# Moving projection units, fill matmuls and gathers at the boundary between two batches of a transformer layer pair

**Profiler page.** One profiled execution on the slowest core, in us unless ns is written; L12 is line 12 of the kernel. 1 busy time (PEld: TensorE's weight loads), 2 busy tenths in 40 slices (PEclk: granted clock), 3 DMA queues, 4 the chain that ended last, 5 costly groups with the idle time before them and its releaser, 6 DMA issues.

```text
span 1792.5 us, 31303 instructions
## 1 busy us (share of the span) xinstructions
PE 1620.8 (90%) x10698; PEld 974.8 (54%) x10698; DVE 1351.2 (75%) x2629; ACT 876.3 (49%) x1294; POOL 255.1 (14%) x255
## 2 busy tenths in 40 slices
PE   5978999993899998999999989999997999999795
PEld 2757899992443336654433656543345654333563
DVE  3675655533689977978999688689978878996685
ACT  1313444450357783343778525157782344778412
POOL 0143223213100212010012020000203010000120
PEclk8988999997889999988999999589998989999997
DMA  3127887873322200031231000312300031210000
GB/s 131 50 70 228 258 252 244 255 229 119 53 37 38 67 26 1 1 69 28 38 73 37 1 1 19 69 28 38 78 14 1 1 77 30 37 27 2 1 0 24
DMA packets 80203, 123.34 MB, mean 69 GB/s; under 512 B 13529, under 2 KB 55770, under 8 KB 80042
## 3 DMA queue, kind: packets, MB, share of 16 engines
q1 hardware_dynamic: 70666, 93.46, 20.1%
q0 software_dynamic: 9376, 27.80, 5.4%
HBM read 76.84 MB, written 18.61 MB: 53 GB/s over the span
## 4 chain that ended last, share of the span: by engine, by line
PE 75%; DVE 13%; issue 4%; ACT 4%; DMA 2%; POOL 1%; SPq 1%; DVEq 0%; ACTq 0%; POOLq 0%
PE PS L1041 15%; PE PS L998 13%; PE PS L923 7%; PE PS L1151 7%; PE PS L911 6%; PE PS L1028 6%; PE PS L1161 4%; PE PS L968 3%; PE PS L982 3%; DVE MX L1561 3%; PE PS L1050 2%; ACT Pb L730 2%; PE PS L861 2%; PE PS L1110 1%; PE PS L1187 1%
## 5 line engine op out<-in xcount | busy, mean ns | idle before, releaser
L1561 DVE TENSOR_REDUCE MX<-PS 128x1 f32<-128x512 f32 x1024 | 637.9, 684 | 64.1 <-PE PS L998 61.7
L730 ACT ACTIVATE Pb<-PS 128x1024 f32<-128x1024 f32 x512 | 511.1, 1026 | 172.1 <-PE PS L1028 171.8
L998 PE MATMUL PS<-Ks,Qs 48*128 48x512 f32 x1024 | 394.3, 482 | 14.9 <-DVE Kl L1515 6.8
L1028 PE MATMUL PS<-Qs,Ks 50*128 50x512 f32 x1024 | 335.8, 460 | 13.8 <-ACT Pb L730 11.4
L1041 PE MATMUL PS<-Pb,V 128*32 128x256 f32 x4096 | 314.6, 397 | 1.0
L998 PEld LDWEIGHTS PS<-Ks,Qs 48*128 48x128 f32 x1024 | 163.4, 197 | 229.0 <-DVE MX L1561 192.5
L1041 PEld LDWEIGHTS PS<-Pb,V 128*32 128x32 f32 x4096 | 91.4, 109 | 161.2 <-ACT Pb L730 85.4
L1028 PEld LDWEIGHTS PS<-Qs,Ks 50*128 50x128 f32 x1024 | 135.8, 189 | 48.8 <-ACT Pb L730 36.1
L923 PE MATMUL PS<-Pb,OT 128*128 128x256 f32 x624 | 141.0, 379 | 0.0
L911 PE MATMUL PS<-Ks,Qs 128*128 128x256 f32 x936 | 127.5, 294 | 6.5 <-DVE Ks L1436 6.5
L911 PEld LDWEIGHTS PS<-Ks,Qs 128*128 128x128 f32 x936 | 119.7, 197 | 9.0 <-DVE Ks L1436 7.9
(11 more groups left out here) (286 smaller groups left out, 1952.3 us busy)
## 6 DMA issues: line engine op xcount, KB each, us to landing
Pb<-W SPq DMA_DIRECT2D x78, 512.0 KB, 4.2
y_slot<-V SPq DMA_DIRECT2D x39, 256.0 KB, 3.7
Qs<-Qh SPq DMA_DIRECT2D x128, 64.0 KB, 2.3
Ks<-Kh SPq DMA_DIRECT2D x120, 64.0 KB, 2.3
V<-b SPq DMA_DIRECT2D x39, 128.0 KB, 3.5
XT<-x_mid POOLq DMA_DIRECT2D x4, 1024.0 KB, 6.2
out<-Pb POOLq DMA_DIRECT2D x4, 1024.0 KB, 7.1
OT<-xT SPq DMA_DIRECT2D x2, 1024.0 KB, 6.4
```

Of the source, the lines that this page charges most:

```text
L730: F["ex"].inc(act.activation(Pb[:, kt % 2, 2 * qh:2 * qh + 2, :], PS[:, 2 * qh:2 * qh + 2, :], ACT.Exp, scale=0.25))
L998: F["slp"].inc(pe.matmul(PS[:, slot_bank(i), :], Qs[rows, p % NB, t * P:(t + 1) * P], Ks[rows, p % NB, kh * HALF:(kh + 1) * HALF], start=T ...
L1028: ins = pe.matmul(PS[:, 2 * qh + a, :], Ks[rows, p % NB, kt * P:(kt + 1) * P], Qs[rows, p % NB, qh * HALF:(qh + 1) * HALF], start=True, st ...
L1561: F["sld"].inc(dve.tensor_reduce(MX[:, p % 2, a, t, kh:kh + 1], PS[:, slot_bank(i), :], AX.X, ALU.max))
```

**Starting point.**

- time, median of 3 runs: 1787.11 us (1781.81 to 1811.92)
- the profiled execution's own time: 1794.11 us
- its span: 1792.5 us
- mean granted TensorE clock: 0.932
- PE busy: 1620.8 us, 90%
- DVE busy: 1351.2 us, 75%
- ACT busy: 876.3 us, 49%
- POOL busy: 255.1 us, 14%

**Computes.**

```python
# layer 0: x = LN(x + scan_layer(x)); x = LN(x + top2_experts(x))   for all batches, first
# layer 1, per batch of 1024 tokens, D = 256, 16 heads of 16:
zn  = (z - mu) / sqrt(var + 1e-5) * ln_w + ln_b
qkv = (zn @ W_qkv + b_qkv).reshape(b, n, 3, 16, 16)
scores = einsum('bhqd,bhkd->bhqk', q, k) / sqrt(16)
attn = softmax(scores)                    # the true row maximum is subtracted
msa  = einsum('bhqk,bhkd->bhqd', attn, v)
x = LN(z + (msa_cat @ W_proj + b_proj))
gate, y = fp4_linear(x, w_gate), fp4_linear(x, w_up)      # 256 -> 704, blocks of 16 quantized
x = LN(x + fp4_linear(silu(gate) * y, w_down))            # 704 -> 256
```

**Modification.** Key units 2 and 3 move ahead of the last down product, where unit 1 already was. Units 4, 5 and 6 stand ahead of the first maxima, unit 7 behind the third one; the wait for all eight evictions moves down to the second value product. The first pair's maxima use three PSUM banks in place of six, and three of them go to a value product in place of four. The fill goes from 54 matmuls of 48 rows and 512 columns a batch to 13 of 128 rows and 256 columns, four of them among the first softmax steps. GpSimd issues one gather at each of 16 steps in place of four gathers at each of four. The last rows of the batch's final norm all go to ScalarE, and GpSimd issues the first key stack before the residual copy.

```diff
 def slot_bank(i):
-    return (4, 5, 6, 0, 1, 2)[i % 6] if i < UN else 4 + (i - UN) % 3
+    return 4 + i % 3
 def value_bank(t):
-    return (3, 7)[t % 2]
+    return (7, 3)[t % 2]
...
 # GpSimd, in sequence(b, more)
-                    for g in range(TT // 2):
-                        F["pv"].wait(pool, b, PVS * (APART * g + 5 * KT - 4))
-                        hold(pool, "pool")
-                        gathers((g,))
+                    for t in range(TT):
+                        for k in range(2):
+                            F["pv"].wait(pool, b, PVS * (2 * t + k + 5 * KT - 4))
+                            hold(pool, "pool")
+                            gather(t, k)
...
                 if more:
+                    first_keys(b, 1)
                     F["dr"].wait(pool, b, TT)
                     residual(b, 1)
-                    first_keys(b, 1)
...
 # ScalarE
-                qk_evac(b, 0, range(4, 8))
                 for t in range(TT):
                     F["vp"].wait(act, b, t + 1)
...
                 if more:
-                    qk_evac(b, 1, (1, 2))
+                    qk_evac(b, 1, (1, 2, 3))
+                    qk_evac(b, 1, (4,))
                 late_root(1)
                 if more:
-                    qk_evac(b, 1, (3,))
-                late_rows(1, range(4, TT))
+                    qk_evac(b, 1, (5,))
+                    late_rows(1, range(0, 3))
+                    qk_evac(b, 1, (6,))
+                    late_rows(1, range(3, 6))
+                    qk_evac(b, 1, (7,))
+                    late_rows(1, range(6, TT))
+                else:
+                    late_rows(1, range(4, TT))
...
 # TensorE
-                for u in range(4, 8):
-                    qk_unit(b, 0, u)
...
-                def keep_warm(n, a=0):
+                def keep_warm(n):
 
                     for k in range(n):
-                        at = ROW * ((a + k) % 2)
-                        pe.matmul(PS[:, 3 if at else 7, :], Qs[at:at + STACK, 0, 0:P], Ks[at:at + STACK, 0, 0:HALF], start=True, stop=True)
-
-                F["qkv"].wait(pe, b, 8)
+                        pe.matmul(PS[:, 7, 0:D], XT[:, k % DC, 0:P], wqkv[:, k % DC, 0:D], start=True, stop=True)
+
+                qk_unit(b, 0, 4)
+                qk_unit(b, 0, 5)
+                qk_unit(b, 0, 6)
+                maxima(3)
+                qk_unit(b, 0, 7)
                 for t in range(TT):
-                    maxima(4 * t + 1)
-                    if t:
-                        F["vv"].wait(pe, b, t)
-                        keep_warm(2, 1)
-                    maxima(4 * t + 3)
+                    maxima(6 + 3 * t)
+                    if t == 1:
+                        F["qkv"].wait(pe, b, 8)
                     values(t)
-                maxima(UN)
+                maxima(UN + SOON)
                 F["vv"].wait(pe, b, TT)
-                keep_warm(18)
-                maxima(UN + SOON)
-                keep_warm(7, 1)
+                keep_warm(4)
                 for n in range(SOON, START):
                     maxima(UN + n + 1)
-                    keep_warm(3, (n + 1) % 2)
+                    keep_warm(1)
...
                         transposed_scores(p, kt, qh)
                         maxima(ahead + (2 if not qh else step if apart else 3))
+                        if m == 0:
+                            keep_warm(2 - qh)
+                        if m == 1 and qh == 0:
+                            keep_warm(1)
...
                 if more:
-                    qk_unit(b, 1, 1)
+                    for u in (1, 2, 3):
+                        qk_unit(b, 1, u)
                 down(TT - 1)
-                if more:
-                    for u in (2, 3):
-                        qk_unit(b, 1, u)
...
 # VectorE
-                qk_low(b, 0, range(4, 8))
...
-                row_maxima(0, UN)
+                qk_low(b, 0, (5,))
+                row_maxima(0, 1)
+                qk_low(b, 0, (6,))
+                row_maxima(1, 4)
+                qk_low(b, 0, (7,))
+                row_maxima(4, UN)
...
                 if more:
                     F["htp"].wait(dve, b, TT)
-                    qk_low(b, 1, (0, 1))
+                    qk_low(b, 1, range(4))
                 ffn_add(TT - 1)
-                late_norm(1, late_statistics("dr", TT - 1), TT // 2, ((2,), (3,)) if more else ((), ()))
+                late_norm(1, late_statistics("dr", TT - 1), 0 if more else TT // 2, (4,) if more else ())
```

More of the change, by code:

```diff
@@ L33 @@
 LEAD, START = 12, 6
-APART, PVS = 4, 2
+PVS = 2
 SOON, LATER = 1, 4
@@ L263, in transformer @@
             **{f"gat{g}": 16 * 4 for g in range(4)}, xin=16, cp=1, svc=1, y1=TT, y2=TT,
-            ve=1, rs=2, nm=1, vel=2, rsl=4, nml=2, zn=TT, xn=1, xw=TT, xa=TT - 2 + TT // 2, xd=2 + TT // 2, x2=1, vm=1, trp=4 + 2, xt=4 + 2, xl=TT - 3,
+            ve=1, rs=2, nm=1, vel=2, rsl=4, nml=2, zn=TT, xn=1, xw=TT, xa=TT - 2 + TT, xd=2, x2=1, vm=1, trp=4 + 2, xt=4 + 2, xl=TT - 3,
             qkp=8, qka=8, qkv=8, vp=TT, vv=TT, **{f"stk{k}": NP // NB * STK - (0 if k else KST) for k in range(NB)}, kst=KST, mrow=16 * 2 * NP,
@@ L492, in fetch, with gather @@
                 F["svc"].inc(pool.tensor_copy(svb[:, :, :], sv[:, bass.ds(b, 1), :, :].rearrange("p o k t -> p (o k) t")))
[L494 to L500, removed]
+            def gather(t, k):
+                F[f"gat{t // 2}"].inc(pool.indirect_dma_start(
+                    (Y1, Y2)[k][:, t, :], None, y_slot[:, :], bass.IndirectOffsetOnAxis(posb[:, k, t:t + 1], 0)), by=16)
             def residual(b, ahead):
@@ L558, in sequence @@
                 if more:
+                    first_keys(b, 1)
                     F["dr"].wait(pool, b, TT)
                     residual(b, 1)
-                    first_keys(b, 1)
                     F["stk0"].wait(pool, b, STK - KST, 1)
-                F["xa"].wait(pool, b, TT - 2 + TT // 2)
-                F["xd"].wait(pool, b, 2 + TT // 2)
+                F["xa"].wait(pool, b, TT - 2 + (TT if more else TT // 2))
+                F["xd"].wait(pool, b, 2 if more else 2 + TT // 2)
                 hold(pool, "pool")
@@ L573, in _ @@
             F["cp"].wait(pool, 0, 1)
-            gathers(range(TT // 2))
+            for t in range(TT):
+                for k in range(2):
+                    gather(t, k)
             residual(0, 0)
@@ L800, in _ @@
             F["xw"].wait(act, 0, TT)
-            qk_evac(0, 0, range(4))
+            qk_evac(0, 0, range(8))
             with act.Fori(0, B - 1) as b:
@@ L1529, in late_statistics, with late_norm @@
                     return dve.bn_stats(stl[:, t, :], R2[:, t, :])
-                def late_norm(i, last, own, ahead_units=((), ())):
+                def late_norm(i, last, own, ahead_units=()):
                     link(last)
@@ L1538, in late_norm @@
                     F["vel"].inc(dve.tensor_scalar(vl[:, :], mvl[:, :, 1], LN_EPS, None, ALU.add))
-                    qk_low(b, 1, ahead_units[0])
+                    qk_low(b, 1, ahead_units)
                     F["rsl"].wait(dve, b, 2 * i + 2)
@@ L1547, in late_norm @@
                     F["nml"].inc(dve.scalar_tensor_tensor(nl[:, :], mvl[:, :, 0], -1.0, rl[:, :], ALU.mult, ALU.mult))
-                    qk_low(b, 1, ahead_units[1])
                     for t in range(own):
@@ L1695, in _ @@
                 F["xw"].inc(dve.tensor_scalar(XN[:, t, :], R[:, t, :], rstd[:, 0, t:t + 1], nmr[:, 0, t:t + 1], ALU.mult, ALU.add))
-            qk_low(0, 0, range(4))
+            qk_low(0, 0, range(5))
             with dve.Fori(0, B - 1) as b:
@@ L1699, in _ @@
             sequence(B - 1, False)
-        assert all(f.seen in (f.per, 2 * f.per) for f in F.values())
+        assert all(f.seen in (f.per, 2 * f.per) for k, f in F.items() if k not in ("xa", "xd"))
+        assert F["xa"].seen + F["xd"].seen == 2 * (2 * TT)
 def kernel(L0_attn_x, L0_attn_A, L0_attn_W_b, L0_attn_b_b, L0_attn_W_c, L0_attn_b_c, L0_attn_D, L0_attn_W_t,
```

**Estimate beforehand.** The bound was taken as the path from a batch's last projection units to its first softmax. Terms 2 + 4 + 1 + 1 = 8 us in each of four batches, 32 us, gave 1787 - 32 = 1755 us, range 1730 to 1786.

**Outcome.** Change in run time: +1.0%.

The changed kernel takes 1809.77 us (median of 42 runs, 1796.16 to 1842.91) against 1795.57 us for the kernel before (42 runs, 1769.89 to 1816.49): 1.0103 times the time, 95% interval 1.0079 to 1.0127. It is slower by 1%, and the forecast was 2% faster. Executions of a kernel come in a faster and a slower state, and each ratio here is taken over the faster ones alone, so that it differs by up to 0.4% from the quotient of the two medians. The profiled execution took 1816.35 us, its span is 1814.8 us.

The account below looks back on a forecast made before the run.

Parts of the forecast that it names:

- The start of a batch moves forward by one unit and an eviction: Before a batch's first maximum: TensorE's start moves forward at most 1.75 + 1.7 = 3.4 us; 2 us counted.
- The six units of one stretch of 10.51 us: Last projection units before a batch's first softmax: TensorE runs six, 1.75 us each, four ahead of the first maximum.
- The pause ahead of the first maximum goes: Pause before 796.20 us removed, full-array work put there; most of 5 us lost at the 0.50 clock goes, 4 counted.
- The fill falls from 54 "long" matmuls to 13 "shorter" ones: Fill in each batch: the transpose of the maxima, at 822.84, loses about 1 us of wait behind fill.
- The second fall of the clock, in the first softmax steps, goes: Clock of 0.58 from 830 to 840 us: may stay; 1 us of it counted as gain.
- VectorE's two evictions among the maxima: VectorE gets two evictions of 0.75 us among the maxima in return for the earlier start.
- the later store and residual: Three key units ahead of the last down product delay both by about 3.5 us, but they are waited for only later.
- The single gathers: Gathers issued singly: claimed to add nothing.
- The way to a slower kernel that was named: Clock falls more with a quarter of the fills and three banks, not six: about 1825 us; over 2% slower given 0.05.

**Why the prediction was wrong.**

It forecast 1755 us (1730 to 1786) and a faster kernel; measured were 1809.77 us against 1795.57, a ratio of 1.0103 (1.0079 to 1.0127).

The main cause of the outcome: at the start of a batch VectorE's loop jumps back to its first instruction, and for 3.63 us no instruction of VectorE can run. Before the change this was hidden behind four rows of layer norm that VectorE still had to do and behind an eviction it had to wait for. The change gave those rows to ScalarE and moved the first maxima 7 us closer to the last down product, so the jump came to stand directly ahead of the first maxima. TensorE, with three PSUM banks for maxima, ran dry for 2.07 us, its granted clock fell from 1.0 to 0.5 (2.4 to 1.2 GHz) right behind that pause, and it stayed there for 34 us, with another pause of 0.92 us in them. With VectorE's passes written out one behind the other, and nothing else altered, the changed kernel took 1785.97 us, ratio 0.9913 (0.9866 to 0.9960); the same edit on the kernel before gave 0.9971 (0.9924 to 1.0019), no certain difference. The profile says the same by itself: the last batch, which has no jump ahead of it, needs 31.7 us from first maximum to softmax in the changed kernel, the two behind a jump 44.3 and 43.8 us.

The jump is not all of it. Even where the clock was up, the way from the first maximum to the softmax grew from 25.0 to 31.7 us a batch: 4.5 us by the new order of the work, for which the earlier start gives back 4 us at each of three boundaries, and 2.2 us by the new fill.

Point by point:

- The start of a batch moves forward by one unit and an eviction, "at most 3.4 us", of which 2 us were counted after VectorE's added evictions. The start did move by 4 us at each of three boundaries (12.1 us from the end of the softmax to the next batch's first maximum), but the net gain was nothing. With the old fill put back the changed kernel needed 29.5 us from the first maximum to the softmax in a batch at a clock of 1.00, where the kernel before needed 25.0 us at the same clock: 4.5 us more, of which VectorE's busy time is 2.5 us. Also, there are three such boundaries and not four. (The six units of one stretch of 10.51 us all stood ahead of the first maximum, not four of them.)
- The pause ahead of the first maximum goes, and with it most of the 5 us a batch at the lower clock; 4 us were counted. This is the step that failed. The pause of 1.7 us did go; another of 2.07 us came behind the third maximum, because the prediction never asked what stood on VectorE between the end of a batch and the first maximum of the next. Of four batches three ran that stretch at 0.61 to 0.65 of the full clock, and the stretches grew from 125.6 to 160.9 us in sum.
- The fill falls from 54 "long" matmuls to 13 "shorter" ones, worth 1 us a batch. The sign was wrong. No price stood behind the two words. The old ones use 48 rows each, in the upper and the lower half of the array by turns, and overlap: 18 of them took 2.34 us, 0.13 us apiece, though the records give each a duration of 0.40 us. A new one uses the whole array and runs in two passes: 0.53 us apiece at the higher clock, 0.87 us at the lower. As an estimate from these, 54 x 0.13 = 7 us became 13 x 0.53 = 7 us at the higher clock and 11 us at the lower, so nothing was saved; and a new one does not overlap with a maximum, so that a maximum with its fill took 1.06 us in place of 0.47. The transpose of the maxima waited 2.2 us behind fill where it was looked at, against 1.6 us before, and in the last batch the stretch took 31.7 us with the new fill and 29.5 us with the old one. Without any fill the changed kernel took 1801.76 us, ratio 1.0021 (0.9983 to 1.0060), and its stretch in the last batch fell from 31.7 to 27.7 us; with neither loop nor fill it took 1768.63 us, ratio 0.9855 (0.9787 to 0.9924). The Trainium skill, "TensorE: Matmul & The Clock Gate", section "Why this matters for your kernels", says that matmuls of few rows whose operands lie in different row groups run at the same time; the 0.13 us apiece agrees.
- The second fall of the clock, in the first softmax steps, goes; 1 us was counted. Right in this profile: that clock was 1.0 in all four batches after, and the softmax stages took 4.6 us less in sum. It is not sure to go: with the passes written out one softmax stage of four ran 40 us at the lower clock.
- VectorE's two evictions among the maxima cost 0.75 us each, as said, and the later store and residual delayed nothing that was seen. The single gathers were not tried alone.
- The way to a slower kernel that was named, less fill and three banks instead of six leading to a lower clock, had the right symptom and not the right reason. With only the new fill the kernel before took 1794.48 us, ratio 0.9954 (0.9905 to 1.0003), and its clock over the whole span was higher, 0.945 against 0.932. With the old fill put back the changed kernel took 1825.82 us, ratio 1.0134 (1.0053 to 1.0215), and its clock was lower, 0.917 against 0.937. What the three banks do alone was not tried.

Open: batch 0 of the changed kernel also ran that stretch at 0.63, and no jump stands ahead of it. There TensorE waited 1.84 us for a DMA of the keys, and unit 7 right behind it ran at the lower clock (3.46 us in place of 1.98); the clock came back, and fell again for 27.3 us behind a pause of 0.54 us. With the old fill put back the same batch had 0.60; it had 0.95 when VectorE's passes were written out and 0.91 without fill, with the same instructions up to the first value products in all of these. Whether that was chance, one profile of each kernel can't tell.

**What to carry to other kernels.**

Before work is moved across a loop's end, look at what each engine's sequencer does there: a jump is free only while its engine has queued work or must wait anyway, and an edit that tidies that work away puts the jump on the path. A starved TensorE costs more than its pause, here 3 us in two gaps and 12 us in the whole stretch; so where one removes a pause, the next engine that TensorE depends on has to be ready too. The price of a fill matmul is the time that a run of them takes divided by their number, at a stated clock and beside the matmuls it stands between, never the mean duration of one.

**What the runs showed of the hardware.**

- VectorE's branch back took 0.06 us and the next instruction of its sequencer came 3.6 to 3.8 us later in the changed kernel, 2.8 us later in the one before; the branch that was not taken, at the end of the third pass, had its successor at once: it was issued at 1482.65 us, and the eviction of unit 5 started at 1482.75 us. The Trainium skill, "Runtime: NRT & Kernel Launch", section "Instruction fetch mechanics", says that a taken branch whose target lies outside the instructions held at hand has to fetch it by DMA first. The times agree with that, and that it is the fetch which takes them is not shown here. The Trainium skill, "Advanced Engine Details and Errata", section "Control Flow Timing", gives about 108 ns for a compare-and-branch; the branch itself took 0.06 us here, and the wait for the next instruction of the sequencer is over 25 times the 108 ns.
- The granted clock did not come back with a busy TensorE alone. At 0.50 it was busy for 10.00 of 10 us in each of two windows of the changed kernel, with value products of the whole array between matmuls of 48 rows, and the clock stayed at 0.50; extra matmuls of 48 rows in the same place changed nothing (0.56 to 0.60 over the stretch). In softmax steps of the kernel with the passes written out it was busy for 39.97 of 40 us at 0.50.
- The clock fell behind pauses of very different length: 1.74 us in the kernel before, 2.07 us in the changed one, 1.15 and 0.98 us in the changed one without fill (low from 800.3 us on), 0.49 us in the one with the passes written out.
- The fill held the clock up and cost more than that gave back: over the whole span the changed kernel had 0.937 with it and 0.921 without, at 1809.77 and 1801.76 us. Without jump and fill the clock was 0.89 to 0.92 over all four stretches, and four executions lay within 4.2 us, where 13 of the kernel before beside them spread over 29.5 us.
